# Drain periods with orders of their own, logits computed by rows, and one expert's load a period sooner, in an RWKV block with a mixture of experts

### What does this kernel compute?

```python
x  = L0_attn_x                      # 4 x 1024 tokens, 256 features
xn = layernorm(x)
# RWKV part: time mix (k, v, r) and channel mix (kk, kv, sr)
h = layer_norm(xn, ln1);  hh = time_shift(h)
k, v, r = (mix(h, hh, tm_m) @ W.T for each of Wk, Wv, Wr)
wkv = one-step wkv of k, v
a = xn + sigmoid(r) * wkv @ Wo.T
h = layer_norm(a, ln2);   hh = time_shift(h)
kv = silu(mix(h, hh, cm_mk) @ Wkey.T) @ Wval.T      # 256 -> 1024 -> 256
attn = a + sigmoid(mix(h, hh, cm_mr) @ Wcr.T) * kv
# experts: 8, the best two of each token, by logits of xn
logits = xn @ gate_w.T;  multiplier, top2 = routing(logits)
ffn = sum_e w_e * ((silu(xn @ w1[e].T) * (xn @ w3[e].T)) @ w2[e].T)   # 256 -> 512 -> 256
out = x + attn + ffn
```

### What does the change do?

- The loop over periods now ends with period 6. Periods 7 to 9 are written out call by call, on ScalarE, VectorE and TensorE, each with an order of its own.
- The order of the calls in the start and in the loop is new on these three engines.
- Logits: before, the gate weights (8 columns) were the stationary operand and 512 tokens moved; the 8 x 512 result was copied to SBUF and turned back by four transposes, for each block. Now 128 tokens are stationary and the 8 gate columns move, so that the logits of all 32 row groups land in rows in one PSUM bank, and one copy takes them all.
- Expert 4's weights are loaded in period 7, ahead of the other experts' loads of period 8.
- Two waits are made stricter, in the shifts: they now name every mix that must have been read.

```diff
-            EARLY = 6
+            EARLY, SOON = 6, 4
...
+                if p == NB - 1:
+                    sp.wait_ge(*m_r.at(NB))
+                    sp.wait_ge(*m_low[MR].at(NB))
+                    load_expert(SOON)
...
                     for e in range(EARLY):
+                        if e == SOON:
+                            continue
                         if e == EARLY - 1:
                             sp.wait_ge(*r_slots.at(1))
                         load_expert(e)
...
-            def gate_out(g):
-                act.wait_ge(*a_gt.at(g + 1))
-                need(act, a_tr, g)
-                act.activation(lgt[:], ps[0:E, 6, :], ACT.Copy).then_inc(*a_lc.one)
-
-            def logits(g):
-                act.wait_ge(*a_tr.at(g + 1))
-                act.activation(logit[:, g * BJ:(g + 1) * BJ, :],
-                               ps[:, 7, 0:BJ * E].rearrange("p (a b) -> p a b", a=BJ), ACT.Copy).then_inc(*a_lg.one)
+            def logits():
+                act.wait_ge(*a_gt.at(NB))
+                act.activation(logit[:, :, :].rearrange("p a b -> p (a b)"), ps[:, 6, 0:NJ * E], ACT.Copy).then_inc(*a_lg.one)
...
+            expert_squares(6)
+            gates(6)
+            key(6, 0)
+            key_high(6, 0)
+            key(6, 1)
+            key_high(6, 1)
+            key(6, 2)
+            key_high(6, 2)
+            second_norm(7)
+            key(6, 3)
+            expert_high(6, 0)
+            key_high(6, 3)
+            expert_high(6, 1)
+            turned(1, h2t, 7, LG2, LB2)
+            key(6, 4)
+            expert_high(6, 2)
+            first_high()
+            key(6, 5)
+            key_high(6, 4)
+            key(6, 6)
+            key_high(6, 5)
+            key(6, 7)
+            key_high(6, 6)
+            key_high(6, 7)
+            high_cr(7)
+            high_ck(7)
+            gates(7)
+            key(7, 0)
+            key_high(7, 0)
+            key(7, 1)
+            expert_squares(7)
+            key_high(7, 1)
+            key(7, 2)
+            key(7, 3)
+            key_high(7, 2)
+            key(7, 4)
+            key(7, 5)
+            key_high(7, 3)
+            key_high(7, 4)
+            key_high(7, 5)
+            expert_high(7, 0)
+            key(7, 6)
+            key_high(7, 6)
+            expert_high(7, 1)
+            key(7, 7)
+            expert_high(7, 2)
+            key_high(7, 7)
...
+            for p in range(2, NB - 1):
                 n, a, c, f, e = p + 1, p, p - 1, p - 2, p - 1
                 if there(f):
                     gated(f)
-                if p == 3:
-                    route_gain(1)
                 if p == 5:
                     route_experts()
                 if p == 2:
                     route_pick(1)
+                if p == 3:
+                    route_gain(1)
+                if p == 2:
                     route_both()
-                if p == NB:
-                    late_scales()
+                if p == 4:
+                    route_slots()
                 if p == 2:
                     route_gain(0)
-                if p == NB - 1:
-                    route_rows()
-                if p == 4:
-                    route_slots()
                 if there(a):
                     residual(a)
+                    second_spread(a)
                 if there(f):
                     finished(f)
...
+            gated(5)
+            finished(5)
+            route_rows()
+            residual(7)
+            expert_top(6)
+            second_spread(7)
+            expert_scale(6)
+            key_low(6, 0)
+            key_low(6, 1)
+            early_scales()
+            key_low(6, 2)
+            shift_two(7)
+            expert_low(6, 0)
+            expert_low(6, 1)
+            key_low(6, 3)
+            expert_low(6, 2)
+            key_low(6, 4)
+            key_low(6, 5)
+            mix_cr(7)
+            key_low(6, 6)
+            key_low(6, 7)
+            first_low()
+            low(CMR, 7, clo[1], chi[1])
+            mix_ck(7)
+            gated(6)
+            low_ck(7)
+            late_scales()
+            finished(6)
+            key_low(7, 0)
+            summed(7)
+            key_low(7, 1)
+            expert_top(7)
+            key_low(7, 2)
+            expert_scale(7)
+            scales(E - 1)
+            key_low(7, 3)
+            key_low(7, 4)
+            expert_low(7, 0)
+            key_low(7, 5)
+            key_low(7, 6)
+            expert_low(7, 1)
+            expert_low(7, 2)
+            key_low(7, 7)
+            gated(7)
+            finished(7)
...
             def norm_gate(g):
                 if g == 0:
-                    pe.wait_ge(*const_ok.at(N_CONST))
                     pe.wait_ge(*const_ld.at(2))
                 pe.wait_ge(*a_xt.at(g + 1))
-                need(pe, a_lc, g)
-                for c in range(HC):
-                    last = pe.matmul(ps[0:E, 6, :], gw[:, c, :], gt[g % 2][:, c, :], start=(c == 0), stop=(c == HC - 1))
+                for j in range(BJ):
+                    n = g * BJ + j
+                    for c in range(HC):
+                        last = pe.matmul(ps[:, 6, n * E:(n + 1) * E], gt[g % 2][:, c, j * P:(j + 1) * P], gw[:, c, :],
+                                         start=(c == 0), stop=(c == HC - 1))
                 last.then_inc(*a_gt.one)
-
-            def norm_back(g):
-                pe.wait_ge(*a_lc.at(g + 1))
-                need(pe, a_lg, g)
-                for j in range(BJ):
-                    last = pe.transpose(ps[:, 7, j * E:(j + 1) * E], lgt[0:E, j * P:(j + 1) * P], id32[0:E, 0:E])
-                last.then_inc(*a_tr.one)
...
             norm_turn(0)
             first_turn(0)
+            key_product(0)
             norm_turn(1)
-            norm_gate(0)
-            key_product(0)
-            norm_turn(2)
-            norm_back(0)
             value_product(0)
             receptance_product(0)
+            norm_gate(0)
+            norm_gate(1)
+            norm_turn(2)
+            out_product(0)
             norm_turn(3)
-            norm_gate(1)
             norm_gate(2)
-            norm_back(1)
-            out_product(0)
+            first_turn(1)
             norm_turn(4)
-            norm_back(2)
             norm_gate(3)
-            first_turn(1)
+            norm_gate(4)
+            second_turn(0)
             norm_turn(5)
-            norm_gate(4)
-            norm_back(3)
-            second_turn(0)
-            norm_turn(6)
             key_product(1)
             norm_gate(5)
-            norm_back(4)
+            norm_turn(6)
             value_product(1)
+            norm_turn(7)
+            receptance_product(1)
             norm_gate(6)
-            norm_turn(7)
-            norm_back(5)
-            receptance_product(1)
-            norm_back(6)
             norm_gate(7)
-            norm_back(7)
             out_product(1)
             gate_product(0)
...
+            gate_product(6)
+            gated_turn(5)
+            out_product(7)
+            expert_sums(6)
+            keys(6, 0)
+            keys(6, 1)
+            keys(6, 2)
+            keys(6, 3)
+            values(6, 0)
+            second_turn(7)
+            keys(6, 4)
+            values(6, 1)
+            keys(6, 5)
+            values(6, 2)
+            keys(6, 6)
+            keys(6, 7)
+            values(6, 3)
+            values(6, 4)
+            values(6, 5)
+            values(6, 6)
+            values(6, 7)
+            gate_product(7)
+            gated_turn(6)
+            keys(7, 0)
+            keys(7, 1)
+            keys(7, 2)
+            keys(7, 3)
+            values(7, 0)
+            expert_sums(7)
+            keys(7, 4)
+            keys(7, 5)
+            values(7, 1)
+            values(7, 2)
+            keys(7, 6)
+            values(7, 3)
+            keys(7, 7)
+            values(7, 4)
+            values(7, 5)
+            values(7, 6)
+            values(7, 7)
```

More of the change, by code:

```diff
@@ L256, in build @@
         a_xn, a_st = Signal("a_xn"), [D(f"a_st{v}") for v in range(5)]
-        a_tp, a_xt, a_gt, a_lc, a_tr, a_lg = (Signal(n) for n in ("a_tp", "a_xt", "a_gt", "a_lc", "a_tr", "a_lg"))
+        a_tp, a_xt, a_gt, a_lg = (Signal(n) for n in ("a_tp", "a_xt", "a_gt", "a_lg"))
         STORE = (0, 1, 2, 3, 4, 2, 3, 2)
@@ L761, in _ @@
             first_norm(0)
-            weights_high(0)
             turned(0, ht, 0, LG1, LB1)
             norm_turned(0)
+            weights_high(0)
+            zero_slots()
             high_k(0)
-            gate_out(0)
+            high_v(0)
+            high_r(0)
+            deltas(0)
+            weightings(0)
+            weights_high(1)
+            receptance(0)
             norm_turned(1)
-            high_v(0)
-            weights_high(1)
-            deltas(0)
             norm_turned(2)
-            high_r(0)
-            weightings(0)
             first_norm(1)
-            receptance(0)
-            gate_out(1)
```

(198 more changed lines are left out.)

34 lines of the change are left out of this document (13 added, 21 removed).

### What does the profiler show before the change?

One profiled execution on the slowest core, in us unless ns is written; L12 is line 12 of the kernel. 1 busy time (PEld: TensorE's weight loads), 2 busy tenths in 40 slices (PEclk: granted clock), 3 DMA queues, 4 the chain that ended last, 5 costly groups with the idle time before them and its releaser, 6 DMA issues.

```text
span 712.1 us, 11947 instructions
## 1 busy us (share of the span) xinstructions
PE 650.8 (91%) x3402; PEld 450.3 (63%) x3403; DVE 470.8 (66%) x830; ACT 430.7 (60%) x684; POOL 326.6 (46%) x293
## 2 busy tenths in 40 slices
PE   2899999999999999994979989999999999999992
PEld 1555677887788888873867744555656555555561
DVE  6889998997999999784596743444444444443430
ACT  3648796996959789583564434454555555554541
POOL 6243100202007878885232005666665767666633
PEclk9999999999999999998989999999999999999997
DMA  8724213306042250705249999999999999999984
GB/s 316 238 75 135 92 30 111 126 9 259 0 179 89 76 191 1 267 1 181 64 55 283 418 273 144 147 168 158 166 164 169 163 163 171 161 170 145 185 118 59
DMA packets 155869, 105.39 MB, mean 148 GB/s; under 512 B 119504, under 2 KB 148432, under 8 KB 154544
## 3 DMA queue, kind: packets, MB, share of 16 engines
q1 hardware_dynamic: 139856, 86.03, 46.2%
q0 software_dynamic: 15680, 18.69, 19.3%
q10 hardware_dynamic: 288, 0.15, 0.1%
HBM read 47.93 MB, written 28.97 MB: 108 GB/s over the span
## 4 chain that ended last, share of the span: by engine, by line
PE 55%; POOL 15%; DVE 10%; DMA 7%; issue 7%; ACT 4%; POOLq 0%; ACTq 0%; DVEq 0%
PE ps L1786 22%; POOL slot_scratch L514 12%; PE ps L1797 11%; PE ps L1553 10%; PE ps L1647 7%; DMA out<-yb,slot_to 5%; PE ps L1601 2%; PE ps L1515 1%; PE ps L1531 1%; DMA htr<-hs 1%; DVE mixf_vc L1144 1%; POOL out L559 1%; POOL rstd L503 1%; PE ps L1621 1%; DVE skl L1006 1%
## 5 line engine op out<-in xcount | busy, mean ns | idle before, releaser
L1786 PE MATMUL ps<-ew,xt 128*128 x852 | 195.6, 379 | 0.0
L559 POOL DMA_INDIRECT out<-yb,slot_to x71 | 112.7, 1587 | 130.1 <-DMA out<-yb,slot_to 69.6
L1786 PEld LDWEIGHTS ps<-ew,xt 128*128 128x128 f16 x852 | 83.5, 98 | 86.5 <-issue 1.1
L1490 DVE SCALAR_TENSOR_TENSOR hh<-ps,gsc,sa 128x512 f32<-128x512 f32 x71 | 53.3, 751 | 127.8 <-ACT sa L917 120.4
L917 ACT ACTIVATE sa<-ps,unx 128x512 f32<-128x512 f32 x71 | 48.8, 687 | 110.6 <-PE ps L1786 110.5
L1797 PE MATMUL ps<-ew,htr 128*128 x852 | 106.6, 275 | 9.6 <-DMA htr<-hs 4.9
L1797 PEld LDWEIGHTS ps<-ew,htr 128*128 128x128 f16 x852 | 80.9, 98 | 42.0 <-issue 25.7
L514 POOL DMA_INDIRECT slot_scratch<-pay,slot x64 | 85.9, 1343 | 19.6 <-issue 19.6
L544 POOL DMA_INDIRECT xg<-xn_scratch,slot_from x71 | 75.6, 1065 | 35.2 <-DVE xs L1311 23.8
L498 POOL TENSOR_SCALAR rstd<-mv 128x4 f32<-128x4 f32 x8 | 6.8, 845 | 157.7 <-DVE mv L1233 157.5
L924 ACT ACTIVATE hs<-hh 128x512 f16<-128x512 f32 x71 | 44.7, 630 | 41.7 <-DVE hh L1490 36.0
(11 more groups left out here) (200 smaller groups left out, 1180.4 us busy)
## 6 DMA issues: line engine op xcount, KB each, us to landing
stage<-wexp_in SPq DMA_DIRECT2D x8, 1536.0 KB
ew_scratch<-ew SPq DMA_DIRECT2D x14, 768.0 KB, 6.1
ew<-ew_scratch SPq DMA_DIRECT2D x14, 768.0 KB, 13.5
x<-x_in SPq DMA_DIRECT2D x8, 512.0 KB, 6.0
xx<-x_in SPq DMA_DIRECT2D x8, 512.0 KB, 3.6
out<-xx SPq DMA_DIRECT2D x8, 512.0 KB, 3.3
xn_scratch<-xq SPq DMA_DIRECT2D x6, 512.0 KB, 3.3
xn<-xn_scratch SPq DMA_DIRECT2D x6, 512.0 KB, 4.4
```

The costliest lines, as they stand in the source:

```text
L559: pool.indirect_dma_start(out=out, out_offset=rows_of(slot_to, i), in_=yb[i % YR][:], in_offset=None, compute_op=ALU.add).then_inc(*e_add[ ...
L1490: dve.scalar_tensor_tensor(hh[i % 2][:], ps[:, UP[i % 2][1], :], gsc[:, i:i + 1], sa[i % 2][:], ALU.mult, ALU.mult).then_inc(*e_h.one)
L1786: last = pe.matmul(ps[:, bank, :], xt[v % XR][:, t, :], ew[:, bass.ds(off + (part + w + c * F), F)], start=(c == 0 and n == 0), stop=(c == ...
```

### How fast was the old version?

| what | value |
|---|---|
| time, median of 3 (lowest to highest) | 716.4 us (713.82 to 716.87) |
| profiled execution, its own time / its span | 713.89 us / 712.1 us |
| TensorE (PE) busy | 650.8 us, 91% |
| VectorE (DVE) busy | 470.8 us, 66% |
| ScalarE (ACT) busy | 430.7 us, 60% |
| GpSimd (POOL) busy | 326.6 us, 46% |
| granted TensorE clock, mean | 0.98 |

### Faster or slower?

Run time went down by 1.7%.

| | before | after |
|---|---|---|
| time, median (lowest to highest) | 715.96 us (713.82 to 716.87) | 703.64 us (702.45 to 704.5) |
| ratio, 95% interval | | 0.9831 (0.9802 to 0.986) |
| span of the profiled execution | 712.1 us | 702.3 us |
| granted TensorE clock, mean | 0.98 | 0.973 |

The profiled execution of before is the quickest of its kernel and that of after the slowest of its own, so the two spans lie 9.8 us apart where the medians lie 12.3 us apart.

What follows compares the result with a forecast made beforehand. TensorE was taken to bound the middle, so savings lay in the start, the drain and the first expert tiles: 1.5 + 4 + 3 + 1.5 = 10 us, from 716.4 to 706.5 us, range 698 to 716.

Steps and rivals of the forecast that it cites:

- The scatters start one operation sooner, 1.5 us: Drain of the periods: slot scatters start one VectorE operation sooner, saving 1.5 us.
- The table load keeps its place, so most of that wait stays: Drain: the table load stays on ScalarE, so most of the 9.9 us ScalarE and 9.0 us TensorE waits remain.
- 3 us from the start: First 75 us, where TensorE idles 19 us: logits by rows need no copy or turn back; 3 us credited.
- the way to the other side: Table wait swallows the start's gain; key lows behind scales stall TensorE at half clock: 721 us; slower by over 0.5%, 0.10.
- the two terms behind the table load: Drain near 360 us, 4 us back, and expert loads at the first tiles, 1.5 us.
- The count that TensorE's own work for the logits stays even: Start: logits by rows save the turn back but need many more weight loads; TensorE's own work counted as even.
- 4 us from the drain: Near 360 us: expert sums ahead of keys, scales behind two key lows, so the value product waits less; 4 us back.
- 1.5 us from the loads: First expert tiles: one 1.57 MB load sooner shortens the queue by 3.8 us; 1.5 us credited because finished(6) gates the rest.
- The fear: First expert tiles: finished(6) now stands behind the late scales and gates the remaining loads, limiting the credit to 1.5 us.
- The tiles follow each other as before: Expert tiles behind the first hidden turn: they follow each other as before, with no gain counted.

Runs made afterwards that it cites:

- the whole drain: Kernel before with only the written-out periods 7 to 9 and expert 4's sooner load; start, logits and loop as before: 703.64 us, ratio 0.9828.

### Why was the prediction right, and which steps of it were not?

**The total.** The forecast was 706.5 us and faster; the kernel took 703.64 us for 715.96, a gain of 12.3 us where 10 were summed. The main cause is the drain of the periods, the last three, in which the pipeline empties: there the sums of expert 6's squares, with the maximum and scale made of them, now stand ahead of the key products, so that some 6 us of small VectorE operations (the expert scales, from 357.0 to 363.1 us before and from 352.9 to 359.5 us after) run while TensorE still has products. With only these put back the kernel took 709.38 us, 5.7 us more. Next comes expert 4's load a period sooner: with it put back 707.38 us, 3.7 us more. Some 3 us are left for the other new places in the drain. The written-out periods and the sooner load, put alone on the kernel before, gave 703.64 us, all of it to within the spread of the executions.

**"The scatters start one operation sooner, 1.5 us": wrong.** The slot scatters of GpSimd fill the table that ScalarE then loads. The first stood at 220.0 us before and at 223.2 us after, behind GpSimd's norm of a block whose statistics came 5 us later (its first operation at 215.5 and 220.7 us). The table load stood at 334.6 us in both, because the 64 scatters took 108.5 us from first to last start where they took 111.1 before. That length is not the change's doing: with the old start it was 108.3, 108.9, 111.1 and 112.9 us in four profiles, with the new one 108.5 to 109.1.

**"The table load keeps its place, so most of that wait stays": right.** ScalarE waited 6.1 us for it after and 9.9 us before, and the six products behind it took 2.92 us in both, for 1.40 at full clock. With the table load moved behind the first gates of period 7, TensorE's wait was gone and the kernel took 696.33 us. This wait was the largest cost left, and the change did not touch it.

**"3 us from the start": wrong, in size and in sign.** Period 2 began 5.3 us later after the change. TensorE came to the product that waits for the table about 4 us later, and waited 4.6 us there for 9.0. None of it was seen at the end: with the old start, logits and loop the median was the same 703.64 us. Of the way to the other side that the forecast named, one half came about, that the table wait swallows what the start brings, but what it swallowed was a loss. So neither these 3 us nor the 1.5 us of the scatters were there, and the total came out near because the two terms behind the table load were larger than counted: that part is luck. Which part of the new start made it later, the order or the logits, was not tried.

The count that TensorE's own work for the logits stays even was right only in the sum, as these rows of before (the product and the turn back, to 100 us) and of after show:

```profile
L1531 PE MATMUL ps<-gt,gw 128*8 128x512 f32 x32 | 16.3, 634 | 0.8 <-ACT lgt L602 0.8
...
L1538 PE MATMUL ps<-id,lgt 8*128 8x8 f32 x32 | 3.3, 207 | 0.7 <-ACT lgt L602 0.7
```

```profile
L1597 PE MATMUL ps<-gw,gt 128*128 128x8 f32 x128 | 19.0, 287 | 0.4 <-ACT gt L601 0.4
```

19.6 us before and 19.0 after. A block's 16 new matmuls take 1.69 us in the chain at full clock and 3.02 us at the low one, and three of the eight blocks ran wholly or mostly at the low one. The Trainium skill, "TensorE: Matmul & The Clock Gate", section "LDWEIGHTS (loading the stationary operand)", puts the time of a weight load, in ns, at its number of columns divided by 1.2: an estimate of 107 ns for 128 columns and 1.71 us for 16 loads. If the new logits cost their weight loads and not their 8 moving columns, that is the 1.69 us of the trace at full clock. It is not the 3.02 us at the low clock, nor the 192 ns (median) of the trace's own records of these loads, which overlap; there the measurements decide.

**"4 us from the drain": the mechanism right, the term too small.** Before, TensorE waited 4.06 us for a value product near 360 us, and the granted clock from 360 to 370 us was 0.66. The wait in the timeline of TensorE before, and then the end of the expert scales on VectorE, with the operation that TensorE waited for right behind them:

```profile
363.91 0.80 PE L1647 MATMUL ps<-skh,wval 128*128 128x512 f32 x1 [4.06 <-DVE skl L1006]
```

```profile
362.90 0.23 DVE L1294 SCALAR_TENSOR_TENSOR uny<-picked,uny 128x71 f32<-128x71 f32 x1
363.16 0.69 DVE L1006 TENSOR_TENSOR skl<-sk,skh 128x512 fp32r<-128x512 f32 x1
```

After, that wait was gone and the clock was 1.00. From the value product that waits for the table to the first up product 70.8 us became 64.8. What the term left out is the half clock behind the wait: the 4 us of wait were counted, and not that the next 18 products took 7.2 us, which take 4.2 at full clock. Both come back together: with the sums put back the same stretch took 70.8 us again. But the place of the sums is not enough by itself: put alone on the kernel before, it shortened the stretch by 2.0 us and the time by 2 us (714.24), since a value product and a key product then waited 1.35 and 1.55 us for others, and the half clock behind the wait for the table cost 1.1 us more in that execution.

**"1.5 us from the loads": the mechanism right, the term too small.** The first down product came 12.3 us behind the first up product, for 14.3 before. The hidden rows of the first tile are turned by a DMA that is issued behind the expert loads. Before, the loads were issued from 387.0 to 405.3 us and the turn, issued at 414.1, landed at 421.4; the DMA engines still moved 369 to 412 GB/s until 418 us. After, with one expert's two loads gone ahead, they were issued from 382.1 to 399.4 us, and the turn was issued at 408.1, when the DMA engines moved 183 GB/s, and had landed when the down product started at 413.4. The term left out two things: the tiles behind also run with fewer gaps (with the load put back they took 1.1 us longer), and a shorter drain moves the first tile towards the loads. On the kernel before, with the sums first and the loads as they were, that turn grew from 7.33 to 8.34 us; the sooner load was then worth 3.4 to 4.6 us. The fear that the last step of block 6 on VectorE (finished(6)), now behind the late expert scales, would hold the loads back cost little: it came about 1 us later against the start of period 8. The Trainium skill, "DMA: Bandwidth & Descriptors", section "Queues, rings and completion order", says that SyncE's DMAs share one row of rings and that each DMA engine takes their descriptors in ring order. By that rule a turn that is issued while loads are queued starts behind them, and the two traces agree; that the turn only shares the DMA engines' bandwidth with the loads would look alike in them, and no run here tells the two apart.

**"The tiles follow each other as before": nearly.** From the first down product to the end it took 288.9 us for 290.6.

**What stays open.** The other new places in the drain are worth about 3 us when the sums and the load are each put back into the changed kernel and the two losses are subtracted from 12.3 us. They are worth 6.0 us between the medians when the two parts alone stand on the kernel before (709.66 us), with executions of the whole drain that spread over 5 us, and 4.0 us by the spans of the profiles. So their size is known to a few us only, and how it divides was not tried. Why the scatters take from 108 to 113 us from first to last start is not explained, and with it the table load of the old start moves by 3.4 us from one profile to another.

### What carries over to other kernels?

Find the point at which the engines wait in both traces, here the table load, and see whether it moved. What is saved ahead of such a point is worth nothing until the engine that stands waiting there is given other work first; one call moved was worth 6 to 7 us, where a whole new start was worth none. Do not take two profiles that agree to the tenth for proof: with the same code up to it, the table load moved by 3.4 us between profiles, and it is the run with the old start put back that shows the start to be worth nothing. In a drain, put what feeds a chain of small operations ahead of bulk work, and move the loads behind it at the same time: a shorter drain alone ran into the load queue.

### What was not expected of the hardware?

A busy TensorE ran at half clock. From 50 to 60 us the engine of the kernel after was busy 9.1 of 10 us, with transposes of 128 columns and the logits' matmuls that move 8 columns each, and the granted clock was 0.50, its level of 1.2 GHz (windows; the last three columns are the clock, the DMA share and GB/s):

```profile
45.00:50.00 5.00, 3.25 (x30) 3.01 (x28) 4.22 (x14) 1.71 (x4) 1.80 (x4) 0.94 0.01 2
50.00:55.00 5.00, 4.11 (x20) 4.14 (x21) 4.93 (x12) 3.11 (x5) 1.79 (x2) 0.50 0.92 316
55.00:60.00 5.00, 5.00 (x25) 5.00 (x26) 4.72 (x13) 1.57 (x4) 2.01 (x3) 0.50 0.00 0
```

Before the change, with the gate weights stationary and 512 columns moving, the same ten microseconds had a clock of 1.00 at 9.0 us busy. The fall itself lies in a wait: TensorE idled 2.64 us from 48.3 to 50.9 us (0.39 us at 49.8 before the change), and the clock fell ahead of the first product behind it:

```profile
48.00:49.00 1.00, 0.25 (x3) 0.01 (x1) 1.00 (x4) 0.71 (x2) 0.92 (x3) 1.00 0.00 0
49.00:50.00 1.00, 0.00 (x0) 0.00 (x0) 0.29 (x2) 1.00 (x4) 0.86 (x2) 0.71 0.00 0
50.00:51.00 1.00, 0.11 (x1) 0.14 (x2) 1.00 (x1) 0.74 (x1) 1.00 (x1) 0.50 0.89 307
```

What is unlike other waits is how long it stayed low: to 63 us, 12 us of busy TensorE, where behind the 4.06 us wait near 360 us of the kernel before, with products that move 512 columns, it was low for 6 us. And once it fell with no such wait: from 30 to 35 us the clock was 1.00, and from 35 to 40 us, busy 4.88 of 5 us behind 1.85 us of the logits' matmuls and a wait of 0.40 us, it was 0.58:

```profile
35.00:40.00 5.00, 4.88 (x25) 4.88 (x26) 5.00 (x11) 0.09 (x2) 0.00 (x0) 0.58 0.09 29
```

The four profiles with the new start all have a clock of 0.50 from 50 to 60 us, the four with the old start 1.00. No run changed the logits alone, so that their small matmuls are the cause is not shown.
